# Token selection, the first norm and layer 0 joined into one region, with gathers in token order and 13 products nobody reads

## The diff under test

The three stages become one, "layer0". The row numbers are multiplied by a mask (`by_eight`), and one product with a second mask puts them in token order, so that four gathers make one part of `h`. Each part is turned, copied to `h` and normed by itself, between the projections of part 0. Thirteen products whose results nobody reads are issued: four after the scores, six after the product of row numbers, three after the first variance. The gathered rows now lie in a buffer that the products of the scores used before.

```diff
+        ("eighth", p[:, None] % 8 == np.arange(8)[None]), ("sixteenth", p[:, None] // 8 == np.arange(16)[None]),
...
-STAGES = ["select", "l0_norm", "l0_attention", "recurrent", "experts", "state_space",
+STAGES = ["layer0", "recurrent", "experts", "state_space",
...
-        rows = ar.take(TOP * D)
+        rows = prod[2]
+        ar.at = 16384
...
-            v.tensor_scalar(idx, idf, C("base"), None, ALU.add).then_inc(*did("row_index"))
+            v.tensor_scalar(idf, idf, C("base"), None, ALU.add).then_inc(*did("row_index"))
+            v.wait_ge(*last())
+            v.tensor_tensor(by_eight.rearrange("p (n r) -> p n r", r=TOP), idf.unsqueeze(1).to_broadcast([P, 8, TOP]),
+                            C("eighth").unsqueeze(2).to_broadcast([P, 8, TOP]), ALU.mult).then_inc(*did("by_eight"))
+            v.wait_ge(*after("tokens"))
+            v.wait_ge(*last())
+            v.tensor_copy(token, bank("vector", "tokens")[:, 0:TOP]).then_inc(*did("token"))
...
-            g.wait_ge(*after("row_index"))
+            g.wait_ge(*after("token"))
...
         def select_tensor(pe):
             pe.wait_ge(c_loaded, 16)
-            for q in range(4):
-                pe.wait_ge(gathered[q], 16 * TOP // 4)
-                ps = fill(pe, f"turn{q}", f"h{q}")
-                for r in range(4):
-                    at = 4 * q + r
-                    ins = pe.transpose(ps[:, r * P:(r + 1) * P], rows[:, at * D:(at + 1) * D], C("ident"))
-                ins.then_inc(*did(f"turn{q}"))
+            pe.wait_ge(*after("score"))
+            warm(pe, 4)
+            ps = fill(pe, "tokens", "token")
+            pe.wait_ge(*after("by_eight"))
+            pe.matmul(ps[:, 0:TOP], by_eight, C("sixteenth"), start=True, stop=True).then_inc(*did("tokens"))
+            warm(pe, 6)
+
+        def warm(pe, n):
+
+            for _ in range(n):
+                pe.matmul(psum[:, 3, :], C("mean"), cs[:, 0:CH], start=True, stop=True)
...
+        l0_norm = Norm("n0", h, xa, ln2, o_t, "h")
...
+            def arrive(c):
+
+                pe.wait_ge(gathered[c], 16 * TOP // 4)
+                ps = big(f"turn{c}", f"h{c}")
+                for r in range(4):
+                    at = 4 * c + r
+                    ins = pe.transpose(ps[:, r * P:(r + 1) * P], rows[:, at * D:(at + 1) * D], C("ident"))
+                ins.then_inc(*did(f"turn{c}"))
...
+                l0_norm.mean(pe, c)
...
+            arrive(0)
+            variance(0)
+            warm(pe, 3)
+            pe.wait_ge(w_loaded, 16)
             for f in range(4):
                 project(0, "q_u", f)
                 project(0, "k_u", f)
+            arrive(1)
             for f in range(4):
                 project(0, "v_u", f)
+            variance(1)
+            arrive(2)
             for f in range(4):
                 project(0, "q_c", f)
                 lookahead(0, f)
+                if f == 1:
+                    variance(2)
+                    arrive(3)
+            variance(3)
...
+            def arrived(c):
+                if c:
+                    v.wait_ge(*after(f"turn{c}"))
+                    v.wait_ge(*last())
+                    v.tensor_copy(part(h, c), bank("vector", f"turn{c}")).then_inc(*did(f"h{c}"))
+                l0_norm.centre(v, c)
+                l0_norm.square_vector(v, c)
+            arrived(0)
+            l0_norm.apply(v, 0)
             copies(0, "k_u", ku, None)
+            arrived(1)
+            l0_norm.apply(v, 1)
+            arrived(2)
+            l0_norm.apply(v, 2)
+            arrived(3)
+            l0_norm.apply(v, 3)
             gates(0)
...
                 for f in range(4):
                     copies(c, "v_u", vu, f, f"t1{c - 1}")
+                if c == 0:
+                    l0_norm.rstd(a, 1)
                 for f in range(4):
...
+                    if f == 1 and c == 0:
+                        l0_norm.rstd(a, 2)
+                if c == 0:
+                    l0_norm.rstd(a, 3)
                 gates(c)
+            a.preload_act_table_set("natural_log_exp_and_others")
...
+            a.activation(part(h, 0), bank("scalar", "turn0"), ACT.Copy).then_inc(*did("h0"))
+            l0_norm.rstd(a, 0)
```

## The computation

```python
# x: 64 x 256 x 128, seen as 128 blocks of 128 tokens (D = 128)
scores = einsum('bsd,d->bs', x, W[0]) + b[0]
_, top_idx = top_k(scores.reshape(B, n_blocks, 128), 16)     # 16 tokens of each block, by rank
h = take_along_axis(x, top_idx + block * 128)                # 2048 tokens
n = layernorm(h)                                             # (x - m) / sqrt(v + eps)
q_u, k_u, v_u, q_c, k_c, v_c = (n @ w for six weights)       # 8 heads of 64
term1 = (q_c v_u^T * scale) * causal
sig = sigmoid(where(causal, -inf, q_u k_u^T * scale))
final = where(causal, q_c k_c^T * scale, -inf) - silu(term1 sig^T)
h = h + (softmax(final) v_c) @ w_out
# ... then a recurrent layer, experts, a state-space layer, routed attention and two more
```

## The kernel as it stood

| what | value |
|---|---|
| median of 3 runs | 1200.23 us (1193.41 to 1209.79) |
| the profiled execution | 1199.83 us, span 1197.8 us |
| PE, DVE, ACT, POOL busy | 79%, 53%, 42%, 14% of the span |
| chain that ended last | PE 57%, DVE 18%, ACT 12%, issue 6%, POOL 3%, DMA 1% |
| norm's passes over 128x512: DVE subtract, ACT Ln, ACT Exp | 0.69, 0.69, 0.72 us each |
| ScalarE's pair of masked copies of one q projection | 1.47 us |

### One profiled run, no edit

The page is one execution under the profiler, slowest core; times in us unless marked ns, Lnnn a source line. Parts: engine busy times, 40 slices in busy tenths (PEclk is TensorE's granted clock), DMA queues, the critical chain, the costliest instruction groups (busy, mean ns, idle before and its releaser), DMA issues.

```text
span 1197.8 us, 32486 instructions
## 1 busy us (share of the span) xinstructions
PE 946.5 (79%) x14196; PEld 571.5 (48%) x14196; DVE 635.8 (53%) x1093; ACT 500.1 (42%) x809; POOL 170.8 (14%) x129
## 2 busy tenths in 40 slices
PE   0188988965799966896799997766898989579777
PEld 0034444443677733554477984333444444334444
DVE  7232535444444437884653223567578685643763
ACT  0154525411544464883643541425222333344743
POOL 6600000000000001121071217200011010100210
PEclk9999999996899987998899998786999999979899
DMA  9150000000000000000523751100000000000001
GB/s 372 33 225 3 3 3 3 4 3 2 2 2 3 3 1 2 4 4 2 207 83 106 214 155 50 36 0 1 1 1 2 2 2 2 2 1 0 3 2 36
DMA packets 24700, 47.27 MB, mean 39 GB/s; under 512 B 2288, under 2 KB 19056, under 8 KB 22896
## 3 DMA queue, kind: packets, MB, share of 16 engines
q1 hardware_dynamic: 19776, 31.00, 6.9%
q0 software_dynamic: 4784, 14.20, 3.9%
HBM read 37.59 MB, written 7.60 MB: 38 GB/s over the span
## 4 chain that ended last, share of the span: by engine, by line
PE 57%; DVE 18%; ACT 12%; issue 6%; POOL 3%; DMA 1%; ACTq 0%; DVEq 0%; SPq 0%; POOLq 0%
PE psum L555 8%; PE psum L873 6%; PE psum L2345 5%; PE psum L1206 5%; PE psum L490 3%; PE psum L1617 3%; PE psum L1626 3%; PE psum L2368 2%; PE psum L807 2%; PE psum L765 2%; PE psum L962 2%; PE psum L1590 2%; POOL arena L1946 2%; PE psum L712 2%; ACT arena L1273 2%
## 5 line engine op out<-in xcount | busy, mean ns | idle before, releaser
L749 POOL TENSOR_TENSOR att<-att,cs 128x1024 f32<-128x1024 f32 x14 | 26.5, 1892 | 667.4 <-DVE att L742 660.3
L873 PE MATMUL psum<-xa,wt 128*128 128x512 f32 x192 | 100.2, 638 | 7.6 <-DVE arena L1018 7.0
L555 PE MATMUL psum<-xa,wt 128*128 128x512 f32 x160 | 80.5, 630 | 5.2 <-ACT arena L2814 2.6
L2345 PE MATMUL psum<-arena,wt 128*128 128x512 f32 x128 | 62.9, 637 | 6.3 <-DVE arena L2411 6.3
L1206 PE MATMUL psum<-arena,wt 128*64 128x64 f32 x1488 | 63.7, 231 | 3.4 <-DVE arena L1337 0.7
L1273 ACT ACTIVATE arena<-psum,small 128x64 f32<-128x64 f32 x126 | 39.6, 314 | 58.7 <-PE psum L1206 52.6
L1206 PEld LDWEIGHTS psum<-arena,wt 128*64 128x64 f32 x1488 | 51.9, 140 | 16.3 <-DVE arena L1337 6.8
L1114 ACT ACTIVATE arena<-psum,cs 128x512 f32<-128x512 f32 x64 | 44.0, 688 | 31.9 <-PE psum L873 27.1
L648 PE MATMUL psum<-cs,arena 128*128 128x128 f32 x16 | 4.4, 432 | 57.8 <-DMA arena<-in_x,arena 57.8
L873 PEld LDWEIGHTS psum<-xa,wt 128*128 128x128 f32 x192 | 32.6, 193 | 33.7 <-issue 20.0
L555 PE MATMUL psum<-ln,wt 128*128 128x512 f32 x80 | 41.7, 675 | 8.6 <-DVE ln L2179 4.8
(11 more groups left out here) (385 smaller groups left out, 2073.6 us busy)
## 6 DMA issues: line engine op xcount, KB each, us to landing
arena<-in_x SPq DMA_DIRECT2D x8, 1024.0 KB, 7.4
wt<-in_w SPq DMA_DIRECT2D x3, 2048.0 KB, 11.6
wt<-in_w SPq DMA_DIRECT2D x1, 3592.0 KB, 19.2
slots_in<-arena SPq DMA_DIRECT2D x1, 2432.0 KB, 10.8
slots_out<-arena SPq DMA_DIRECT2D x19, 128.0 KB, 1.9
arena<-slots_in SPq DMA_DIRECT2D x15, 128.0 KB, 4.2
wt<-in_w SPq DMA_DIRECT2D x1, 1792.0 KB, 9.6
out<-arena SPq DMA_DIRECT2D x4, 256.0 KB, 2.3
```

Of the source, the lines that this page charges most:

```text
L555: ins = pe.matmul(ps[0:m, 0:rhs.shape[-1]] if len(rhs.shape) == 2 else ps[0:m, :].rearrange("p (a b) -> p a b", b=rhs.shape[-1]), lhs, rhs ...
L749: g.tensor_tensor(at.vz.rearrange("p (n x d) -> p n x d", x=2, d=16), at.vt.rearrange("p (n d) -> p n d", d=16).unsqueeze(2).to_broadcast( ...
L873: pe.matmul(ps, W(name, f * P, (f + 1) * P), part(xa, c), start=True, stop=True).then_inc(*did(f"{name}{c}.{f}"))
L2345: ins = pe.matmul(ps, w(e), part(item_x(i), e), start=b is None and e == 0, stop=e == E2 - 1)
```

## On the chip

The kernel needs nearly the same time, 0.38% less.

The changed kernel takes 1194.3 us (median of 20 runs, 1189.58 to 1196.19) against 1198.3 us (20 runs) for the kernel before: a ratio of 0.9962, 95% interval 0.9948 to 0.9976, or some 4 us less.

What follows compares the result with a forecast made beforehand. The prediction took one chain ahead of layer 0's projections, where TensorE waits for input, as the bound. First projection 17.5 us earlier, much given back, first k_c product near 90.5 rather than 94.9: 4 us less, 1196 us, between 1187 and 1205.

Steps and rivals of the forecast that it cites:

- First gather 5.2 us later: Ahead of the gathers: four unread products, eight instructions, take 7.3 us from 37.05, so gathers start near 44.9, 5.2 later.
- First projection at 60.5: Layer 0, part 0 going ahead alone: its first projection comes at 60.5, 17.5 us earlier than 78.04.
- Much is given back by norms between the projections: Layer 0: three norms between projections stretch 16.9 us to about 30; first k_c product near 90.5 rather than 94.9.
- What follows is unchanged: Behind the first k_c product: nothing changes, so the kernel takes 4 us less.
- Slower, if the gaps keep TensorE at the slow pace in thirteen products: Strongest way to end slower: thirteen products cost 0.9 us more each, 12 us, and the kernel takes 1208 us.

## Looking back

### Why the prediction was right, and where it was not

The time forecast, 1196 us within 1187 to 1205, held, and so did the 4 us less. But the reasoning was half right: it put all 4 us into layer 0 and said that what follows is unchanged.

**The main cause of the measured gain is not in the edited stage.** In the traces, the last h of layer 0 comes 1.6 us earlier, while a stretch of layer 1's attention, whose code is the same, takes 64.1 us instead of 68.3. There TensorE stopped three times in runs of short 64x32 products, 5.6 us in all, with nothing shown that it waited for; after the change these stops come to 0.6 us. Over the whole trace, its stops of 0.4 us or more with no releaser shown come to 12.6 us instead of 15.9. The change has moved TensorE's instructions in their stream. The kernel before, with eight unread products added at the start, where TensorE is idle and nothing waits for them, took 1196.32 us against 1199.38 (ratio 0.9968, 0.9952 to 0.9984), and that stretch 64.4 us; all stops together came to 13.3 us. The changed kernel without its thirteen unread products kept the shorter head to within 0.4 us and yet took 1201.33 us against 1200.2 (1.0007, 0.9988 to 1.0027), with the stretch at 68.1 us and 18.5 us of stops. With the thirteen put back, all at the start, where they fill no gap of the head, it took 1194.41 us (0.9952), with 64.4 us and 11.6 us of stops. The number of instructions goes with it: TensorE's matmul and weight-load instructions are 28392 before and 28380 without the thirteen, where the stretch keeps its stops, and 28416 to 28432 in the changed kernel and the other variants, where it takes 64.1 to 64.4 us.

That these stops are waits for instructions is inferred from their place in the trace: each ended 2.4 to 2.7 us after one 16 KB packet of the instruction queue, at 546.05, 554.45 and 560.10 us. The same holds for all 23 stops of 0.4 us or more in these short products, in the traces of the two kernels and of six variants of them: each ended 2.3 to 2.9 us after such a packet. Most of the 112 packets go with no such stop: the kernel before has 10 of 0.4 us or more without a releaser in the whole trace; but in this stretch three cost 1.42 to 2.58 us each. Whose instructions a packet carried is not shown by the trace. Only the count speaks for TensorE's: with the eight unread products, where nothing but its stream was edited, there are 113 packets instead of 112; over all eight traces, 112 go with 28380 and 28392 matmul and weight-load instructions, 113 with 28416 to 28432. Which shifts are good was not mapped either.

The terms of the sum:

- *First gather 5.2 us later, because four unread products ahead of the row numbers take 7.3 us.* Measured 3.8 us: the eight matmul instructions took 5.62 us, 0.70 each instead of 0.91. The mechanism was right: without the four, the gathers started at 40.85 instead of 43.50, and the kernel took 1190.59 us (0.9915, 0.9885 to 0.9945). The other nine unread products earn their place: with the four alone left out the first k_c product came at 87.24, with all thirteen left out at 92.02, against 92.37 in the changed kernel.
- *First projection at 60.5.* Measured 60.11, in part by luck: the first rows were turned 1.4 us sooner than forecast, at 49.99, while the way from there took 10.1 us instead of 9.1. Some 0.8 us of that are the three unread products after the first variance: part 0 is normed at 59.24, but TensorE works on them until 60.11.
- *Much is given back by norms between the projections, 16.9 us stretched to about 30, first k_c product 4 us earlier.* Measured 32.3 us and 2.5 us. The chain that the prediction named, where VectorE copies the next part only after applying the norm before, was the right one: with the copies put ahead, the first k_c product came at 88.23 instead of 92.37 and the kernel took 1191.08 us (0.9915, 0.9892 to 0.9939). In the changed kernel this order of VectorE takes back all that the early start gains: with the copies put ahead and all four norms before the first projection, which then started 15.2 us later, the first attention terms of part 0 were masked at 98.79 against 98.96, and the kernel took 1192.49 us (0.9947, 0.9922 to 0.9972). With the copies ahead and the early projections kept, they were masked at 94.82.
- *What follows is unchanged.* This step failed. Beside the 4.2 us of that stretch, the one ahead of it took 71.5 instead of 73.8 us at a granted clock of 0.88 instead of 0.84. This 2.3 us is not shown to come from the change: in five of the six variants the same stretch took 73.7 to 73.9 us. From 569 to 1084 us the changed kernel lost 3.1 us again. Of these, 1.6 are one more stop of the same kind, which the kernel before does not have; the rest stays open. All six variants have such a stop there, of 1.5 to 2.2 us, and lost 2.7 to 3.5 us from 809.5 to 1084 against the kernel before: moving the instructions costs in one place and pays in another. That the whole came to the forecast 4 us is a coincidence of two halves.
- *Slower, if the gaps keep TensorE at the slow pace in thirteen products.* It did not happen: the first sixteen matmul instructions took 7.03 us, 0.44 each. Slow were the mean and the variance of part 0, 2.08 us each against 1.1, and the products from 78 to 83 us, at a granted clock of 0.66, where a q_c projection took up to 1.82 us against 1.02.

### What to carry to other kernels

Before a small gain is credited to the edited stage, compare the same landmarks in the stages behind it; and as a control, put about as many unread instructions of that engine as the edit added into a place where nothing waits for them. In a pipeline of parts, let no engine finish part n (its last pass) ahead of the first pass of part n+1 that another engine waits for; here the copies put ahead of the apply brought the first k_c product forward by 4.1 us. Unread products that keep TensorE busy belong behind the product on which the chain hangs, and should run right up to the next real one: without the four, where six of them did both, the mean of part 0 took 1.12 us, and in the changed kernel, with a gap of 1.75 us behind the six, 2.08.

### What the runs showed of the hardware that was not expected

Groups of 64 and 128 products of 64x32 were cut, after 47 to 95 of them in 0.61 to 1.39 us, by stops of 1.42 to 2.58 us, and whether they were cut depended on 32 instructions some 530 us earlier: the kernel before stops there for 5.6 us, and for 0.9 us with the eight unread products added at 15.89.

A granted clock of 1.00 can be a column without a record. Without the thirteen products, the mean of part 0 took 2.07 us for two matmul instructions in this window, which reads 1.00:

```profile
48.00:60.00 12.00, 7.40 (x11) 2.33 (x10) 2.08 (x3) 2.66 (x4) 9.09 (x10) 1.00 0.19 49
```

With the thirteen at the start of the program the same mean took 2.07 us too, and the same window reads 0.50:

```profile
48.00:60.00 12.00, 7.39 (x11) 2.33 (x10) 2.08 (x3) 2.69 (x4) 9.01 (x10) 0.50 0.19 50
```

The first trace has no record of the clock ahead of 62.1 us, and the column shows 1.00 up to there; in the second the records start at 18.9 us. So early in a trace the column alone does not tell TensorE's pace; the mean duration of a known product does, 1.12 us for this mean where the clock is on record at 1.00 (with only the four products ahead of the row numbers left out).
